# Later loads for the experts' tables, narrower waits at the first normalisation, and unread products on TensorE in an eight-core transformer block

## What was changed

It has three parts.

- First stage: the first input tile is loaded in two halves by two queues, and VectorE waits for each half when it comes to it. ScalarE used to wait for all eight small tables; now it waits for scale and shift of the first normalisation alone (two tables), then does an exponential of 128x2 elements into a tile that nobody reads. The other six tables are waited for after the first keys.
- Second stage, GpSimd: the tables of the experts stage (biases, router weights, an identity) were loaded and waited for in head 0, ahead of the first expert's weights. Now the weights begin in head 1, the tables are loaded in head 10, and the wait for them stands behind the loop.
- Second stage, TensorE: behind each second one of the 24 raw products ahead of the first shifted one stand products of 512 columns whose result nobody reads, one each at the first six places and three each at the last six, 24 in all. They write a bank that the first shifted products overwrite.

```diff
--- before.py
+++ after.py
@@ -79,6 +79,7 @@
         qw, kw, vw = (sb(n, [P, DC, LAT]) for n in ("qw", "kw", "vw"))
         ln1g, ln1b, ln2g, ln2b = (sb(n, [P, DC]) for n in ("ln1g", "ln1b", "ln2g", "ln2b"))
         qb, kb = sb("qb", [LAT, 1]), sb("kb", [LAT, 1])
+        first_exp = sb("first_exp", [P, DC])
         vb = sb("vb", [P, LAT])
 
         ident = sb("ident", [P, P])
@@ -152,7 +153,9 @@
         in_split = [sem("wk_split"), sem("wq_split")]
         feat_split = sem("feat_split")
         small_ld = sem("small_ld")
-        x_ld, x_norm_ld, x_first_ld = sem("x_ld"), sem("x_norm_ld"), sem("x_first_ld")
+        x_ld, x_norm_ld = sem("x_ld"), sem("x_norm_ld")
+        x_first_ld = [sem(f"x_first_ld{i}") for i in range(2)]
+        gain_ld = sem("gain_ld")
         made = sem("made")
         set_up = sem("set_up")
         late_ld = sem("late_ld")
@@ -182,7 +185,7 @@
         parts_stored, v_stored = sem("parts_stored"), sem("v_stored")
         U_USES = 3 * NT
         FFN = [bank[:, 0:D] for bank in (NUM[0], NUM[1], U, TR)]
-        SMALL = 16 * 8
+        SMALL = 16 * 6
         K_EARLY = 5
         block = ctx.enter_context(nc.Block())
 
@@ -197,7 +200,7 @@
 
         @block.sync
         def _(sp):
-            sp.dma_start(x_norm[:, :, :], xs[:, 0:NT, :]).then_inc(x_first_ld, 16)
+            sp.dma_start(x_norm[:, 0:NT // 2, :], xs[:, 0:NT // 2, :]).then_inc(x_first_ld[0], 16)
             for i, name in enumerate(("L0_attn_Wk", "L0_attn_Wq")):
                 sp.dma_start(staged(i), by_chunk(a[name])).then_inc(in_ld[i], 16)
             sp.wait_ge(small_ld, SMALL)
@@ -341,6 +344,8 @@
             def statistics(k, g, src):
 
                 for t in range(NT):
+                    if k == 0 and g == 0 and t % 2 == 0:
+                        v.wait_ge(x_first_ld[t // 2], 16)
                     own.mark(v.bn_stats(stats[:, t, :], src(t)))
                 v.wait_ge(dve, own.n)
                 for t in range(NT):
@@ -577,7 +582,6 @@
 
             v.memset(vt[:, :, DH:DH + 1], 1.0).then_inc(set_up, 1)
             v.memset(state[:, :, :, :], 0.0).then_inc(set_up, 1)
-            v.wait_ge(x_first_ld, 16)
             statistics(0, 0, x_tile)
             normalise(0, 0, x_tile, xn)
             split_input(0, 0)
@@ -607,15 +611,18 @@
 
         @block.scalar
         def _(s):
-            for dst, name in ((ln1g, "L0_attn_ln1_g"), (ln1b, "L0_attn_ln1_b"), (ln2g, "L0_attn_ln2_g"), (ln2b, "L0_attn_ln2_b")):
+            s.dma_start(x_norm[:, NT // 2:NT, :], xs[:, NT // 2:NT, :]).then_inc(x_first_ld[1], 16)
+            for dst, name, loaded in ((ln1g, "L0_attn_ln1_g", gain_ld), (ln1b, "L0_attn_ln1_b", gain_ld),
+                                      (ln2g, "L0_attn_ln2_g", small_ld), (ln2b, "L0_attn_ln2_b", small_ld)):
                 s.dma_start(dst[:, :], a[name].rearrange("(c p) -> p c", p=P),
-                            allow_slow_non_contiguous=True).then_inc(small_ld, 16)
+                            allow_slow_non_contiguous=True).then_inc(loaded, 16)
             s.dma_start(qb[:, :], a["L0_ffn_q_b"].rearrange("(h e d) -> h e d", h=H, e=2)[:, 0, :]
                         .rearrange("h (d o) -> h d o", o=1), allow_slow_non_contiguous=True).then_inc(small_ld, 16)
             s.dma_start(kb[:, :], a["L0_ffn_k_b"].rearrange("(p o) -> p o", o=1), allow_slow_non_contiguous=True).then_inc(small_ld, 16)
             s.dma_start(own_step[:, :], a["own_step"]).then_inc(small_ld, 16)
             s.dma_start(vb[:, :], a["L0_ffn_v_b"].rearrange("(o n) -> o n", o=1).broadcast_to([P, LAT])).then_inc(small_ld, 16)
-            s.wait_ge(small_ld, SMALL)
+            s.wait_ge(gain_ld, 32)
+            s.activation(first_exp[:, :], ln1g[:, :], ACT.Exp)
 
             def take_turned(k, g, c, dst, gain=None, shift=None):
 
@@ -702,6 +709,7 @@
                 take_turned(0, 0, c, feat, ln1g, ln1b)
             keys(0, range(PAIRS))
             s.wait_ge(set_up, 2)
+            s.wait_ge(small_ld, SMALL)
             for g in range(STEPS):
                 body(g, g == 0, g == STEPS - 1)
             for c in range(DC):
@@ -1032,6 +1040,7 @@
 LAST = 32
 
 GROWTH = 8
+COLD = 12
 
 TAIL = H * KEY_TILES - LEAD - GROWTH + PARTIALS
 
@@ -1078,8 +1087,6 @@
     pool.wait_ge(ec.made, 3)
     pool.tensor_copy(ec.iota[:, :], ec.iota_i[:, :]).then_inc(ec.made, 1)
     pool.memset(ec.minus_half[:, :], -0.5).then_inc(ec.made, 1)
-    pool.wait_ge(ec.made, 5)
-    pool.wait_ge(ec.ld, ec.LD)
 
 
 def softmax_attention_stage(nc, a, scratch, w1, w2, ec):
@@ -1253,11 +1260,15 @@
                 split_tops(g)
                 if g == 0:
                     pool.wait_ge(v_set, 2)
+                elif g == 1:
+                    load_weights(0)
+                elif g < 2 + E:
+                    split_weights(g - 2)
+                elif g == 2 + E:
                     experts_constants(pool, a, ec)
-                    load_weights(0)
-                elif g <= E:
-                    split_weights(g - 1)
-
+
+            pool.wait_ge(ec.made, 5)
+            pool.wait_ge(ec.ld, ec.LD)
             pool.wait_ge(num_ld, 16)
             for i in range(2):
                 pool.tensor_tensor(num[:, i, :], num[:, i, :], num[:, i + 2, :], ALU.add).then_inc(num_added, 1)
@@ -1414,9 +1425,16 @@
                                      pt[:, r % (2 * PARTIALS), :], start=(quad == 0), stop=(quad == QUADS - 1))
                 last.then_inc(av_quad, 1)
 
+            def keep_busy(n):
+
+                for _ in range(n):
+                    pe.matmul(S2[1][:, :], ks[0:ROWS, 0, 0:P], ks[0:ROWS, 0, 0:512], start=True, stop=True)
+
             pe.wait_ge(b_made, 2)
             for k in range(LEAD):
                 raw_and_turn(k)
+                if k % 2:
+                    keep_busy(1 if k < COLD else 3)
             for k in range(H * QUADS):
 
                 at = k * PARTIALS
```

## The computation

```python
# x: (2, 2048, 256)
def attn(x):                      # causal linear attention, 16 heads of 64, plus a feed-forward of 1024
    h = layernorm(x) * ln1_g + ln1_b
    Q, K, V = phi(h @ Wq), phi(h @ Wk), h @ Wv          # phi = elu + 1
    S, z = cumsum(K outer V), cumsum(K)                 # along the tokens
    x = x + ((Q @ S) / max(Q . z, 1e-6)) @ Wo
    return x + gelu((layernorm(x) * ln2_g + ln2_b) @ Wf1) @ Wf2
def ffn(x):                       # softmax attention, 16 heads, 8 of 16 dimensions scored, then experts
    Q, K, V = x @ q_w + q_b, x @ k_w + k_b, x @ v_w + v_b
    mla = softmax(Q[..., :8] @ K.T / sqrt(8)) @ V @ o_w + o_b
    w = top 2 of 8 of softmax(mla @ router_w + router_b), made to sum to 1
    return x + 0.3 * sum_e w[e] * (gelu(mla @ w1[e] + b1[e]) @ w2[e] + b2[e])
x = layernorm(x + attn(x))
x = layernorm(x + ffn(x))
```

## Baseline

| | |
|---|---|
| measured time, median of 3 runs | 913.59 us (913.42 to 914.08) |
| profiled execution's own time | 910.83 us |
| span of its slowest core (core 3), mean granted clock | 909.1 us, 0.901 |
| spans of cores 0 and 1, clock | 875.3 us, 0.958 and 873.0 us, 0.960 |
| spans of cores 4 and 5, clock | 893.3 us, 0.939 and 896.7 us, 0.934 |
| spans of cores 2, 6 and 7, clock | 908.4 us, 0.904; 905.5 us, 0.904; 907.3 us, 0.906 |
| busy time on core 3: TensorE, VectorE, ScalarE, GpSimd | 839.5, 510.1, 358.5, 164.4 us |

### Its profile

One profiled execution on the slowest core, in us unless ns is written; L12 is line 12 of the kernel. 1 busy time (PEld: TensorE's weight loads), 2 busy tenths in 40 slices (PEclk: granted clock), 3 DMA queues, 4 the chain that ended last, 5 costly groups with the idle time before them and its releaser, 6 DMA issues. The chain is left out here.

```text
span 909.1 us, 13447 instructions; the slowest of 8 cores (873.0 to 909.1 us)
## 1 busy us (share of the span) xinstructions
PE 839.5 (92%) x5316; PEld 591.8 (65%) x5316; DVE 510.1 (56%) x959; ACT 358.5 (39%) x604; POOL 164.4 (18%) x241
## 2 busy tenths in 40 slices
PE   2999999999999999999999873799999999799896
PEld 2788878888988888888888760112222222278796
DVE  4632444445464554565444555766776887365456
ACT  1721125431253422355122310256666777532121
POOL 3450001000010000100000102577673000100001
PEclk9888888899999999999999985578888999879999
DMA  8310001000010000010000005433230110300000
GB/s 245 69 55 1 1 1 47 1 1 1 1 60 18 1 1 2 13 41 0 2 1 1 30 1 152 40 132 124 84 124 26 38 39 23 83 1 1 1 2 23
DMA packets 20506, 33.78 MB, mean 37 GB/s; under 512 B 7884, under 2 KB 13668, under 8 KB 20092
## 3 DMA queue, kind: packets, MB, share of 16 engines
q1 hardware_dynamic: 14108, 16.42, 6.5%
q0 software_dynamic: 4672, 16.44, 6.2%
q10 hardware_dynamic: 1664, 0.07, 0.1%
HBM read 28.30 MB, written 4.57 MB: 36 GB/s over the span
## 5 line engine op out<-in xcount | busy, mean ns | idle before, releaser
L1277 DVE TENSOR_REDUCE tops<-raw 128x1 f32<-128x1024 f32 x128 | 151.8, 1218 | 56.0 <-PE raw L1374 55.9
L1356 ACT ACTIVATE pt<-shifted 128x512 f32<-128x512 f32 x242 | 134.4, 599 | 77.3 <-PE shifted L1402 76.9
L1374 PE MATMUL raw<-ks,qs 96*128 96x512 bf16 x256 | 102.3, 443 | 16.8 <-DMA ks<-k_parts 12.9
L1402 PE MATMUL shifted<-qs,ks 96*128 96x512 bf16 x242 | 100.7, 423 | 0.6 <-ACT pt L1356 0.5
L1402 PEld LDWEIGHTS shifted<-qs,ks 96*128 96x128 bf16 x242 | 23.6, 100 | 96.9 <-ACT pt L1356 69.7
L1413 PE MATMUL av<-pt,v_all 128*9 128x512 f32 x512 | 74.7, 659 | 0.1
L841 PE MATMUL num_den<-vt,work 128*128 128x65 f32 x512 | 73.9, 269 | 0.0
L841 PEld LDWEIGHTS num_den<-vt,work 128*128 128x128 f32 x512 | 70.4, 199 | 0.0
L731 PE MATMUL upd<-wo,work 128*128 128x256 f32 x256 | 61.0, 394 | 0.8 <-ACT work L655 0.8
L838 PE MATMUL num_den<-state,qT 128*128 128x130 f32 x256 | 57.5, 307 | 0.9 <-ACT work L674 0.8
L1374 PEld LDWEIGHTS raw<-ks,qs 96*128 96x128 bf16 x256 | 25.8, 105 | 49.4 <-issue 28.3
(11 more groups left out here) (222 smaller groups left out, 1443.8 us busy)
## 6 DMA issues: line engine op xcount, KB each, us to landing
w_in<-in_L_ffn_w POOLq DMA_DIRECT2D x16, 512.0 KB, 4.9
ks<-k_parts SPq DMA_DIRECT2D x16, 288.0 KB
x<-in_x POOLq DMA_DIRECT2D x4, 512.0 KB, 4.5
x<-in_L_attn_Wf POOLq DMA_DIRECT2D x4, 512.0 KB, 4.3
x_norm<-in_x POOLq DMA_DIRECT2D x3, 512.0 KB, 5.1
k_parts<-parts SPq DMA_DIRECT2D x12, 128.0 KB, 2.3
qs<-q_parts SPq DMA_DIRECT2D x16, 72.0 KB
kT<-in_L_attn_Wk SPq DMA_DIRECT2D x1, 1024.0 KB, 9.1
```

The costliest lines, as they stand in the source:

```text
L1277: v.tensor_reduce(tops[:, tile // NT % 2, tile % NT, half:half + 1], S1[half][:, :], axis=AX.X, op=ALU.max)\
L1356: s.activation(pt[:, r % (2 * PARTIALS), :], score_bank(r), ACT.Exp, scale=KPH ** -0.5).then_inc(exp_done, 1)
L1374: last = pe.matmul(S1[unit % 2][:, part * 512:(part + 1) * 512], qs[0:ROWS, h % KEY_SETS, tile * P:(tile + 1) * P], ks[0:ROWS, h % KEY_SET ...
L1402: pe.matmul(score_bank(r), ks[0:ROWS, h % KEY_SETS, c * P:(c + 1) * P], qs[0:ROWS, h % KEY_SETS, :], start=True, stop=True).then_inc(shift ...
```

## Forecast, written ahead of the run

The prediction took TensorE to bound the kernel nearly everywhere, at a speed set by the granted clock. Its terms summed as 913.6 - 2.0 - 1.9 - 3 = 906.7 us, range 896 to 915.

## Measured

New time over old: 1.0067, so slower.

The kernel became slower. The ratio of its time to that of the kernel before is 1.0067, with a 95% interval of 1.0039 to 1.0095: medians of 34 runs each are 918.76 us and 914.30 us. The ratio leaves disturbed executions out and the medians do not (five of 945 us and more stand in each list), so the medians' own ratio, 1.0049, is not the measure. The profiled execution took 923.32 us against 910.83 us.

The account below looks back on a forecast made before the run.

Parts of the forecast that it names:

- The tables' term: Second stage, head 1: without GpSimd's wait for the router bias, about 1.9 us gained on the slowest core.
- The first normalisation: First stage: ScalarE starts at about 12.9 us instead of 14.64, 1.8 us plus a few tenths, 2.0 in the sum.
- one assumption about it: Second stage, clock after the unread products: it stays at 0.81 for as long as before; called the largest uncertainty.
- net gain of 3 us: Start of second stage: unread products raise the clock some 10 us earlier; first quads gain about 6 us, net 3.
- one way to the other side: Unread products bring the 0.81 stretch on without shortening it, cost 4.6 us or more, 915 us; slower by over 0.2%: 0.12.
- the case that they do not raise the clock: Unread products do not raise the clock sooner, cost 4.6 us or more against 3.9 gained, 915 us; slower by over 0.2%: 0.12.

## Review

### Why the prediction missed

**The main cause.** The experts' small tables were moved from the first head of the attention to its eleventh, and there they delay the one small transfer that TensorE waits for in each head: the copy of the next head's maxima. The experiments on this ran on other chips than the comparison, where the kernel before took 882 us instead of 914 and no core had a stretch at 0.81. With this move alone the kernel took 0.30% longer there (ratio 1.0030, 1.0006 to 1.0053), and TensorE waited 4.3 to 9.1 us in one place where it did not wait before. With the tables back in the first head and the rest of the change kept, the ratio was 0.9978 (0.9954 to 1.0003). Most of the wait is one transfer of 16 KB, the first biases of the experts, fetched value by value (4096 values of four bytes). The whole change took 884.38 us on one chip, ratio to the kernel before 1.0018; with only this transfer laid out in rows of 128 bytes it took 878.40 us, ratio 0.9955. The transfer then landed after 3.2 us instead of 9.3 on the slowest core. The Trainium skill, "DMA: Bandwidth & Descriptors", section Bandwidth, says that transfers under 64 KB are dominated by their descriptors; both of these are of 16 KB, and the run shows how far apart two such layouts are.

**The tables' term had the wrong sign.** The prediction took "without the wait, about 1.9 us are gained" for the whole effect. The wait at head 1 did go. What failed is the step that the transfers cost nothing where they were put; the prediction gave no reason for it. In the kernel before they already kept GpSimd waiting for 7.39 us, and its window from 580 to 584 us has the transfer engines 87% busy while they moved 5 GB/s; the prediction read this as a wait to be removed and not as a time in which the transfer engines are taken. In head 10 the copy of the maxima was issued in the middle of it, at 720.79 us, and TensorE, idle for 5.43 us, fell to a granted clock with means of 0.58 and 0.73 in the next two stretches of five microseconds. Measured on a chip without stretches at 0.81, the term was +0.30% or 2.6 us, not -1.9 us.

**The first normalisation was worth nothing at the end, not 2.0 us.** The prediction let ScalarE start at about 12.9 us on the slowest core and gain 1.8 us by it. On the slowest core after it started at 13.73, since the shift of the normalisation itself landed only then: the narrower wait ended on one of the two tables that are needed. Over the eight cores the mean start went from 16.06 to 14.33 us, so the early gain was nearly as large as forecast. It did not last. On one chip, two kernels that differ by this part alone took 0.9978 and 0.9981 of the time of the kernel before (both with the unread products, the first with the early start), and two others 1.0030 and 1.0030 (both with the tables in head 10). Each of these has an interval of 0.0021 to 0.0025 on either side, so the times alone do not rule out a gain of 2 us; the profiles show where it went. In the kernel with the early start and the tables in head 10, the first gelu starts at 132.7 us (mean of eight cores), and without the early start at 134.5; the last gelu of the stage starts at 505.7 and 505.6. On core 0 the gelus of the four steps begin at 131.5, 253.3, 375.1 and 489.0 us with the early start and at 135.8, 256.9, 378.0 and 491.4 without it: 121.8 against 121.1 us for each of the first two full steps. Every core shows these two lengths, to 0.1 us, in every profile, outside the stretches at 0.81, the comparison's own profiles among them. TensorE has no longer waits there. The products that read the normalised input are: on core 0, from 256 to 378 us, one of these groups without the early start, and then with it (the last two numbers before the idle time are us in all and mean ns of one):

```profile
L738 PE MATMUL kq<-feat_parts,wq 128*128 128x512 f32 x24 | 5.8, 389 | 0.0
```

```profile
L746 PE MATMUL kq<-feat_parts,wq 128*128 128x512 f32 x24 | 5.9, 395 | 0.0
```

The other groups with this input have up to 6 ns more each, and over the some 200 products of a step that is about the 0.7 us (an estimate from these means). The early start came with a new tile of 8 bytes per partition, which shifts the addresses of the tiles behind it, this input's among them; whether that is the reason was not tried.

**The unread products raised the clock sooner than forecast, and one assumption about it failed.** The forecast was a clock that rises some 10 us earlier, a stretch at 0.81 that stays as long as before, and a net gain of 3 us. On the slowest core the granted clock had a mean of 0.79 from 4 to 9 us behind the first raw product, where before it stood at 0.50 for over 20 us. The first shifted product came 2 us later for it. Alone on the kernel before, on a chip without stretches at 0.81, the products gave a ratio of 0.9981 (0.9958 to 1.0005), 1.7 us, and between two kernels with the biases in rows 0.28%, 2.5 us. Both point to a gain of about the size that was forecast, and neither is clear of the noise. (Twelve products at 0.43 us are 5.2 us, and not the 4.6 of the prediction; nothing turns on it.) But on the chip of the comparison the stretch at 0.81 grew, from 107 to 119 us in the attention before to 136 to 141 us after, since it began earlier and ended where it had ended before, 147 to 149 us behind the first raw product. The prediction had named this as one way to the other side: products that bring the 0.81 stretch on without shortening it. So much of that case did happen; the case that they do not raise the clock did not.

**The sum.** Without stretches at 0.81 the tables' +0.30% and the products' -0.19% make +0.11%, and two runs of the whole change gave +0.18% and +0.12%. So the parts account for it there, within their intervals. The forecast was 906.7 us, in a range of 896 to 915; the ratio puts it at 1.0067 times 914, about 920.

**What stays open.** On the chip of the comparison, where cores spend long stretches at 0.81, the change cost 0.67%, about 6.1 us, and no experiment ran under such stretches. So half a per cent of it is argued from the two profiles, one execution each. They place it in the attention. From the first raw product to the end of the last shifted one, the cores with both stretches took 224.7 to 226.5 us before and 230.0 to 232.6 us after, 6.1 us more in the mean; cores 0 and 1, which ran there without a stretch at 0.81, took 210.5 and 208.5 us before and 212.9 and 210.5 us after, 2.2 us more. Both kinds have the wait for the rows, 5.4 to 8.0 us and 6.0 to 6.4 us. Both had short waits at the first two turns before, 3.7 to 4.8 us and 4.1 to 5.9 us together (cores 4 and 5 had 8.6 and 8.7 us, so that the cores that gain most by the removed wait were not the slowest). What differs most is what the products bought. On core 1 the time at 0.50 from the first raw to the last shifted product fell from 31 to 11 us and the time at 1.00 rose from 177 to 200. On core 3 the time at 0.50 fell from 31 to 16 us, the time at 0.81 rose from 117 to 138, and the time at 1.00 stayed at 76 to 77. A clock that rises to 0.81 gives back less than one that rises to 1.00, while the unread products cost the same. This fits the excess, and a kernel without the unread products on such a chip would settle it; none was run.

### What to carry to other kernels

A wait for small transfers in the profile can be a time in which the transfer engines are taken: here they were 66 to 87% busy while moving 5 to 46 GB/s. Before moving such loads, look for the small transfer on the critical path that will meet them in the new place, and how much slack it has: here it was issued 5.1 us before it was needed (720.79 and 731.30 less 5.43), and the biases' load took 6.5 us on that core and up to 10.0 on others. Lay tiny tables out so that each partition reads one run: the layout alone was worth 0.63%, some 5.6 us, here, against the 1.9 us that moving them was meant to save. The kernel that showed this reads the biases in another order and so gives another output; to use it, they have to lie in memory in the order in which the kernel wants them. Loading them where no per-head copy is due is the other way, and it was not tried. A narrowed wait gains only down to the slowest of what is still awaited, and a gain at the start of a stage is a gain only if the stage's own length stays: compare the same instruction at the start and at the end of the stage.

### What the runs showed of the hardware

- One 16 KB load of four-byte values, issued at 718.07 us, and the loads around it held the transfer engines so that a 3 KB copy issued at 720.79 reached its reader only at 731.30. On another chip such a load landed after 9.3 us, and in rows of 128 bytes after 3.2 us.
- With an unread product behind each second raw one, TensorE had no idle time in the first 5 us from the first raw product on, and the granted clock had a mean of 0.79 in the stretch from 4 to 9 us behind it; without them it stayed at 0.50 for over 20 us, with TensorE busy for 3.25, 3.40, 1.08, 3.53, 3.96 and 4.00 us of the six stretches of 4 us from 560 to 584.
- The stretch at 0.81 comes to some cores and not to others of the same program and the same die: cores 0 and 1 ran at 1.00 in the first stage while cores 2 and 3 ran at 0.81, in both profiles. The Trainium skill, "TensorE: Matmul & The Clock Gate", Part 1, tells of a peak-current limiter that takes a whole die to 13/16 once three of its cores run dense matmuls. The level agrees with the 0.81 of the rows; that it takes the whole die does not, and the measurement decides. On three other chips the same program showed no such stretch in the runs compared, and took 882 us instead of 914.
- The stretch at 0.81 in the attention ended 147 to 149 us behind the first raw product on all twelve cores of two profiles that had one, whether it had begun for good 16 to 19 us behind that product (after) or 33 to 45 us (before).
- The same products of 512 columns, with one operand in a tile that a new tile of 8 bytes per partition had shifted, took 395 ns instead of 389.
